# Rotary layers: two band copies and the carried keys on VectorE, and a rotation placed ahead of the transpose

### Which function is being tuned?

```python
def attn_layer(x, Wqkv, qs, ksc, Wo):
    ...
    q = l2norm(q) * qs
    k = l2norm(k) * ksc
    ...
    q = q * cos * scale + rotate_half(q) * sin * scale
    inv = 1.0 / scale
    k = k * cos * inv + rotate_half(k) * sin * inv
    out = local_attention(q, k, v)      # windows of 32 rows; each looks at its own 32 keys and the 32 before
    ...
    return out @ Wo

for i in range(DEPTH):                  # DEPTH = 6, 16 heads of 64
    x = attn_layer(shift_tokens(x), Wqkv[i], q_scale[i], k_scale[i], Wo[i]) + x
    x = ffn_layer(shift_tokens(x), ln_g[i], ln_b[i], W1[i], b1[i], W2[i], b2[i]) + x
```

### What was edited?

The two remaining copies onto the block diagonal go from ScalarE to a new `make_band` on VectorE, with a semaphore of its own, and so does the scaled copy of the carried keys (`next_keys`). On VectorE `rotate(t, 0)` moves from behind `attention_sum(t - 3)` to ahead of `turn_probabilities(t - 2)`.

```diff
@@ tensor: attend(t)
                 pe.wait_ge(pool_banded, upto(t))
+                pe.wait_ge(dve_banded, upto(t))
@@ scalar
-            def next_keys(t):
-                act.wait_ge(t_sb, upto(t, 4))
-                nc.scalar.activation(kT[:, (t + 1) % 2, :, 0:W32], kT[:, t % 2, :, P:P + W32], ACT.Copy,
-                                     scale=tab["kfac"][:, 0:1]).then_inc(k_next, 1)
...
-                quarters = [(q, True) for q in range(POOL_BANDS, WPT)] + [(q, False) for q in range(WPT)]
-                for q, own in quarters[3 * part:3 * part + 3]:
-                    last = nc.scalar.copy(*band_copy(q, own))
+                for q in (2 * part, 2 * part + 1):
+                    last = nc.scalar.copy(*band_copy(q, False))
...
                 if has(t - 1, n_items):
-                    next_keys(t - 1)
                     probabilities(t - 1)
@@ vector
+            def make_band(t):
+                if t == 0:
+                    dve.wait_ge(zeroed, 1)
+                dve.wait_ge(o_ps, upto(t - 1))
+                dve.drain()
+                for q in range(POOL_BANDS, WPT):
+                    last = nc.vector.tensor_copy(*band_copy(q, True))
+                last.then_inc(dve_banded, 1)
+
+            def next_keys(t):
+
+                dve.wait_ge(t_sb, upto(t, 4))
+                dve.wait_ge(scored, upto(t - 1))
+                nc.vector.tensor_scalar(kT[:, (t + 1) % 2, :, 0:W32], kT[:, t % 2, :, P:P + W32], tab["kfac"][:, 0:1], None,
+                                        ALU.mult).then_inc(k_next, 1)
...
                     softmax(t - 2)
+                if has(t, n_items):
+                    rotate(t, 0)
+                if has(t - 2, n_items):
                     turn_probabilities(t - 2)
+                    make_band(t - 2)
                 if has(t - 3, n_items):
                     attention_sum(t - 3)
-                if has(t, n_items):
-                    rotate(t, 0)
                 if has(t - 4, n_items):
                     gate(t - 4)
                 if has(t, n_items):
                     rotate(t, 1)
                     rotate(t, 2)
+                if has(t - 1, n_items):
+                    next_keys(t - 1)
```

More of the change, by code:

```diff
@@ L2005, in rotary_stage @@
         a_ps, h_sb, f_ps, f_sb = k.sem("a_ps"), k.sem("h_sb"), k.sem("f_ps"), k.sem("f_sb")
-        zeroed, summed = k.sem("zeroed"), k.sem("summed")
+        zeroed, summed, dve_banded = k.sem("zeroed"), k.sem("summed"), k.sem("dve_banded")
         w_in = [[k.sem(f"{part}_in{i}") for i in range(2)] for part in ("projections", "output", "feed")]
```

### Where does the old version spend its time?

How to read it: one execution, slowest core, us unless ns; L and a number is a source line. 1 busy time by engine, 2 the same in 40 slices (tenths; PEclk the granted TensorE clock), 3 DMA queues, 4 the chain that set the end, 5 groups by cost and what they waited for, 6 DMA issues and landing times. The chain is left out here.

```text
span 1853.3 us, 53767 instructions; the slowest of 8 cores (1838.8 to 1853.3 us)
## 1 busy us (share of the span) xinstructions
PE 1610.1 (87%) x22173; PEld 1000.5 (54%) x22173; DVE 1409.1 (76%) x2270; ACT 1427.9 (77%) x2655; POOL 590.4 (32%) x844
## 2 busy tenths in 40 slices
PE   4799999999999983687886699748999999999996
PEld 2233333333333342576775478534777776777775
DVE  6899999999999956777642545447787887888872
ACT  3599999999999983476754367525898998998985
POOL 1000000000000001222221400037687786877870
PEclk8799999999999996899998899969999999999997
DMA  4400010010000005000002210011010101110000
GB/s 116 137 2 2 1 37 2 2 37 1 2 2 2 2 1 150 2 2 2 2 2 49 63 17 7 7 44 26 12 41 14 39 24 39 25 50 14 2 2 8
DMA packets 62243, 45.95 MB, mean 25 GB/s; under 512 B 27172, under 2 KB 57320, under 8 KB 61232
## 3 DMA queue, kind: packets, MB, share of 16 engines
q1 hardware_dynamic: 60416, 41.73, 8.2%
q10 hardware_dynamic: 1584, 0.79, 0.2%
HBM read 34.31 MB, written 8.19 MB: 23 GB/s over the span
## 5 line engine op out<-in xcount | busy, mean ns | idle before, releaser
L896 DVE TENSOR_REDUCE fa_mxb<-fa_pM 128x2 f32<-128x1024 f32 x512 | 587.7, 1216 | 23.3 <-PE fa_pM L767 23.2
L884 ACT ACTIVATE fa_pexp<-fa_pS 128x512 f32<-128x512 f32 x1024 | 546.3, 596 | 38.2 <-PE fa_pS L809 20.3
L823 PE MATMUL fa_pO<-fa_pexp,A_vst 128*32 128x256 f32 x4096 | 329.9, 391 | 7.0 <-ACT fa_oS L873 5.4
L809 PE MATMUL fa_pS<-A_qst,A_kst 51*128 51x256 bf16 x2048 | 274.8, 274 | 2.6 <-ACT A_qst L861 2.3
L767 PE MATMUL fa_pM<-A_kst,A_qst 51*128 51x512 bf16 x1024 | 251.4, 389 | 20.9 <-DVE fa_mxb L896 7.2
L809 PEld LDWEIGHTS fa_pS<-A_qst,A_kst 51*128 51x128 bf16 x2048 | 94.2, 95 | 227.9 <-ACT fa_pexp L884 186.1
L706 POOL CAST fa_mpart<-fa_mx 128x8 bf16<-128x8 f32 x32 | 6.3, 198 | 573.0 <-DVE fa_mx L900 573.0
L2469 POOL TENSOR_TENSOR D_qc<-D_qc,D_qs 128x256 f32<-128x256 f32 x256 | 178.0, 728 | 3.4 <-DVE D_ss L2369 3.2
L823 PEld LDWEIGHTS fa_pO<-fa_pexp,A_vst 128*32 128x32 f32 x4096 | 83.3, 108 | 133.4 <-issue 77.4
L2095 PE MATMUL D_pj<-D_wqk,D_xs 128*128 128x512 f32 x256 | 141.1, 640 | 5.3 <-DVE D_xs L2356 3.0
L2504 POOL TENSOR_TENSOR D_qn<-D_qc,D_rn 128x512 f32<-128x512 f32 x128 | 129.4, 1042 | 0.2 <-POOL D_qc L2469 0.2
(11 more groups left out here) (298 smaller groups left out, 3211.9 us busy)
## 6 DMA issues: line engine op xcount, KB each, us to landing
D_wqk<-L_ffn_Wqkv SPq DMA_DIRECT2D x6, 1024.0 KB, 6.2
stack_parts<-A_parts SPq DMA_DIRECT2D x24, 192.0 KB, 3.4
D_wv<-L_ffn_Wqkv SPq DMA_DIRECT2D x6, 512.0 KB, 7.0
D_wo<-L_ffn_Wo SPq DMA_DIRECT2D x6, 512.0 KB, 3.9
A_qst<-stack_parts SPq DMA_DIRECT2D x12, 192.0 KB
A_kst<-stack_parts SPq DMA_DIRECT2D x12, 192.0 KB
D_w<-L_ffn_W SPq DMA_DIRECT2D x6, 341.0 KB
stack_parts<-A_parts SPq DMA_DIRECT2D x24, 64.0 KB, 1.8
```

The lines of the kernel that those rows point to most:

```text
L809: last = nc.tensor.matmul(score_bank(i)[:, half * QS:(half + 1) * QS], kst[rows, par, j // 2, keys], qst[rows, par, j // 2, q0:q0 + QS], s ...
L823: last = nc.tensor.matmul(pO[32 * j:32 * j + 32, to], vst[:, n // NQ % 2, 2 * kt + half, j, :], pe_[:, kt % 2, j, cols], start=(kt == 0 an ...
L884: nc.scalar.activation(pe_[:, kt % 2, j, :], score_bank(place["scores", n, kt, j]), ACT.Exp, scale=float(HD0) ** -0.5).then_inc(e_sb, 1)
L896: nc.vector.tensor_reduce(mxb[:, n % 2, qt, 2 * jj:2 * jj + 2, kb], pair_bank(i), AX.X, ALU.max).then_inc(max_sb, 1)
```

### How long did it take before?

| what | value |
|---|---|
| median of 3 runs | 1857.69 us |
| profiled execution | 1855.08 us, span of its slowest core 1853.3 us |
| 1300 to 1852 us of the span (rotary part), busy of 552.0 | PE 515.0, ACT 482.8, DVE 426.8, POOL 393.8 |
| granted clock there | 0.97 |
| L2307, band copies, ACT | 615 ns each, 160 |
| L2292, carried keys, ACT | 494 ns each |
| L2366, L2366, L2369, one rotation, DVE | 678, 677, 671 ns |
| L2421, transpose of the probabilities, DVE | 1245 ns, 32 |

### What was expected?

ScalarE's and TensorE's stretches in series set about 17.2 us per item; TensorE's delay of 2.1 to 2.6 us over 32 items, taken as 76 us on 1858, gave 1934 us, 8 in 10 between 1905 and 1952.

### What happened to the run time?

Change in run time: +5.6%.

| | before | changed |
|---|---|---|
| median | 1857.66 us | 1962.34 us |
| profiled core's span | 1853.3 us | 1961.4 us |
| VectorE's maximum to the next, undisturbed item | 17.18 us | 20.07 us |
| the same, mean of all 31 | 17.56 us | 20.98 us |

The changed kernel takes 1.056 times as long (95% interval 1.054 to 1.057), 104.7 us more. The executions in which one die ran at a lower clock than the other are left out of this and every other ratio, but not out of the medians in the table. An undisturbed item is one with the step length that recurs most: 17.18 to 17.21 us in 21 of the 31 steps before, 20.06 or 20.07 us in 11 of the 31 of the changed kernel.

The account below looks back on a forecast made before the run.

Parts of the forecast that it names:

- ScalarE's relief is worth next to nothing: ScalarE's band and key copies run beside TensorE's stretch, so the 1.7 us shed per item buy almost nothing.
- the rotation can't fill VectorE's wait: On VectorE, the first rotation waits for GpSimd's normalised chunk until about 1578.7, starting only 0.35 us sooner than before.
- the sum's delay reaches the end through the bank: VectorE's attention sum ends at 1582.8 to 1583.3, frees TensorE's PSUM bank late, and everything TensorE does next hangs behind it.
- TensorE's delay, 2.1 to 2.6 us per item: TensorE's work from feature chunk 1 on comes this much later per item, 67 to 83 us over 32 items.
- a small addition of 0.35 to 0.6 us each: VectorE's two band copies after the transpose, each estimated below a 128x512 VectorE pass of 0.68 us.

### Why the forecast of a slowdown was right and its size too small

**Main cause.** The change holds VectorE's attention sum back, and this sum frees the PSUM bank into which TensorE turns chunk 1 of the features. It holds it back twice: by the rotation, which waits about 3.1 us for GpSimd to normalise the chunk it overwrites, and by the two band copies. The sum starts at 1583.18 where it had started at 1578.89, TensorE idles 2.6 us ahead of chunk 1, and an undisturbed item goes from 17.18 to 20.07 us. With a second buffer for that chunk, so that the rotation has nothing to wait for, the kernel took 1.015 times the time before instead of 1.056; with the sum put ahead of the band copies as well, 1.0047. In both kernels VectorE does all of the moved work, so it is the order and the waits that cost, and the amount of work hardly does.

**That ScalarE's relief is worth next to nothing: right.** The forecast said that ScalarE's band and key copies run beside TensorE's stretch of the item. With the two copies left out of the kernel before, and nothing put in their place, the time fell by 0.4% and the undisturbed item stayed at 17.18 us. That the key copy buys nothing either was not tried by itself.

**That the rotation can't fill VectorE's wait: right.** Forecast to start at about 1578.7, it started at 1578.86. With the rotation moved alone, VectorE waited the same 3.1 us per item for GpSimd, the item took 18.66 us and the kernel 1.020 times the time before.

**That the sum's delay reaches the end through the bank: right in kind, incomplete.** With the sum alone put ahead of the rotation, TensorE's wait for the bank vanished, but the item only went from 20.07 to 19.28 us: VectorE's own round, 3.0 us of waiting and 16.3 us of work with its short gaps, stood right behind. The wait was then for TensorE's output projection, ahead of the sum, and ended within 0.1 us of GpSimd's normalised chunk. The forecast named one path where two were nearly equal.

**The term that was mis-sized: TensorE's delay, 2.1 to 2.6 us per item.** It measured 2.89 us. The two copies took 1.17 us, near the upper end of the estimate; the sum ended at 1583.47, just past the forecast 1583.3. TensorE resumed at 1583.53, and its first transposes after the idle time took 0.66 us for four, where eight in one group take 1.04. Thirty-one steps at 2.89 us are 90 us, 7 above the top of the estimate. By itself this would have given about 1948 us, still inside the stated range of 1905 to 1952.

**The term that was missing: TensorE's clock.** The forecast charged the idle time once, and had no term for the clock behind it. By the traces this is what took the time out of its range. In twelve of the 31 items the granted clock fell to 1.2 GHz after it, for some 3 us, and they took 21.25 to 21.95 us, 17 us more in all than twelve undisturbed ones. The sum of all steps agrees: 650.4 us are 28 us more than 31 undisturbed items of 20.07 us, and the 544.2 us of before were 12 us more than 31 of 17.18 us, so 16 us are new. 90 and 16 us make the measured 106 us between the first and last of VectorE's maxima, one per item. That is for the profiled core of each kernel; by the median of the eight cores the steps went from 537.2 to 649.1 us, and 22 of these 112 us are in longer items. With the sum put first TensorE has no idle time of that length, and it had full clock from 1400 to 1700 us where the changed kernel had 0.96. No run changed the clock by itself, so this share is read from the traces and not shown by an experiment.

**What the experiments corrected in the forecast's picture.** The copies were treated as a small addition of 0.35 to 0.6 us each. With the rotation put back in its old place and only the copies and keys on VectorE, the kernel took 1.045 times the time before: the copies then run while GpSimd normalises, and take 2.10 us for two, and the rotation behind them makes TensorE's third projection chunk wait another 1.1 us. An undisturbed item took 19.50 us, and in eleven of 31 the clock fell as well, to items of 20.67 to 20.91 us.

### What carries over to other kernels?

A wait looks like room for other work only until one reads what that work itself waits for: here the filler needed a result that the same engine delivers after the one being waited for, and a second buffer was what made the slot usable. When work is put into an engine's stream, look behind it for the first instruction that frees something for the engine that sets the pace, and put the work after that one. An idle time of the matrix engine should be charged above its length where the trace shows that its clock falls after it: by 1.2 to 1.9 us here, for each item in which it fell.

### What did the runs show of the hardware that was not expected?

- The same VectorE copy of 32x512 f32, SBUF to SBUF, took between 417 and 1306 ns. Two took 1.17 us when GpSimd had finished its multiplications, and 2.10 us beside them; GpSimd's four normalising multiplications took 4.41 us then instead of 4.04. The 1.17 us are not free of GpSimd either, since its own two band copies began beside them and took 1.57 us, against 1.33 in the kernel before. The Trainium skill (GPSIMD Engine Reference, 1. Specifications) says that GpSimd shares its SBUF interfaces with VectorE, and that instructions in a two-port mode contend with it; the trace agrees, with these 1.17 and 2.10 us. The Trainium skill also says (VectorE: DVE Perf Modes, Mode 2×_2P — use both read ports for one tensor) that an f32 copy within SBUF can run in such a mode; the shortest copy, 417 ns against ScalarE's 615 for the same shape, is in keeping with that.
- An idle time of TensorE of 2.66 us was followed by the lower clock in one item, and in the next by full clock. After the single idle time of mostly 1.25 us in the kernel with the rotation moved alone, none of 28 was followed by the lower clock. But with the rotation put back and the copies on VectorE, two idle times of 0.7 and 1.13 us, with four transposes between them, were followed by it in eleven of 31 items, and in others not. So the length of one idle time doesn't settle it, and what does stays open.
